# Keys of tokens and context projected in one pass, and a new order of tasks in a software-pipelined two-layer attention kernel

## The chip, the cores and the metric

The kernel runs on one core of a Trainium2 chip. The metric is the device time of one execution in microseconds (us), lower is better. One sequence after another goes through the core, 32 in all.

## The reference

Two layers over a batch of 32. Cut to what matters:

```
x (32, 256, 256), ctx (32, 77, 256), mask (32, 77); all float32; 16 heads of 16
layer 0:  q, k, v = split(x @ w_attn + b_attn)
          ck, cv  = split(ctx @ w_attn[:, D:] + b_attn[D:])      same weights as k, v
          a_self  = merge(softmax(causal(q k^T / 4)) v) @ w_o + b_o
          a_cross = merge(softmax(q ck^T / 4 + mask) cv) @ w_o + b_o
          n = LN(x + 0.5 (a_self + a_cross));  h = LN(n + gelu(n @ w_fc) @ w_m)
layer 1:  X = h + softmax(h ctx^T / 16) ctx
          out = relu(X @ W1^T + b1) @ W2^T + b2 + X
```

## The kernel before

Each sequence passes through seven stages (ages 0 to 6). The program is unrolled: `body` of each engine is called 38 times (32 + `DEPTH`), and in body i a line `do(a, step, ...)` works on sequence i - a, if there is one. So the five lists of `do` lines are the order of the work, written out by hand as a table, one list for each engine; engines meet through semaphores alone, and an engine may be a body ahead of another. `TURNS` says in which order the uses take the six PSUM banks (bank 0 to 2: scores; 3 to 5: the rest; "o": the attention's products), and `take` makes TensorE wait for the use before.

The part around the change:

- `load_x` (SP) brings the channel-major x and context; `project` (TensorE) makes, in three steps, the keys of the tokens, the keys of the context and the queries, for two groups of eight heads each. `project_high` (ScalarE) writes the bf16 first part with bias into `qk_p`, `project_rest` (VectorE) the float32 rest into `qk_r`, `project_mid` (ScalarE) the second and `project_low` (GpSimd) the third part. Three bf16 parts stand for one float32 value.
- `stack` holds, for one sequence, [102 rows, 16 heads, 589 columns] in bf16: six slots of 16 rows with pairs of parts of Q and K, two rows of the mask, four of the row maxima. There are two buffers, so the stack of sequence n can only be filled when the last scores of n-2 have been taken: `stack_middle`, `stack_high` and `stack_lowest` wait for `t_ready` of n-2, then for `qk_mid`, `qk_hi`, `qk_low` of n. `spread` issues the copies, all from SP's queue and within SBUF: 5 for the first parts (and one for the mask rows), 3 for the middle, 2 for the lowest.
- `row_scores` m = 0 to 17 (TensorE) computes scores by rows for the maxima; m = 0 waits for all copies of that sequence: `stack_hi`, `stack_mid`, `stack_low`. `mask_rows` and `row_max` (VectorE) take the maxima; `max_transposes`, `max_high`, `max_low`, `max_rows` carry them into the stack.
- `numerators` q, n (TensorE; four quads of heads, five banks each) computes the scores again, transposed; their last bank is `numerators, 3, 4`, and each bank increments `t_ready`. `exps` (ScalarE), `clear_masked` and `split` (GpSimd), `products` (TensorE), `norm` and `add_parts` (VectorE) finish the attention.
- `att_transposes`, `output_projection`, `n_transposes`, `up`, `down`, `h_transposes`, `scores2`, `p2_transposes`, `products2`, `relu_in`, `relu_out` are the later matmuls, float32 all of them.

In the first body `stack_lowest` also issues, behind its copies, the constant rows of the stack and the 14 loads of the other weights.

The waits that matter here, on SP and on TensorE:

```
def stack_middle(s):
    wait(sp, t_ready, T_BANKS * (s.n - 1))
    sp.wait_ge(qk_mid, s.n + 1)
    spread(s, 1, PLACES[1], stack_mid)
...
pe.wait_ge(stack_hi, 16 * HI_LOADS * (s.n + 1))
pe.wait_ge(stack_mid, 16 * MID_LOADS * (s.n + 1))
pe.wait_ge(stack_low, 16 * LOW_LOADS * (s.n + 1))
```

Of the kernel before, what the change touches and what calls it, by code (L numbers as in the profile page):

```python
# [15 lines left out]
P = 128  # L16
# [28 lines left out]


# [13 lines left out]
    0: (("num", 0, 2), ("num", 3, 2), ("num", 6, 2), ("num", 7, 2), ("num", 9, 2), ("row", 3, 1), ("num", 13, 2),  # L60
        ("num", 15, 2), ("row", 7, 1), ("row", 8, 1), ("row", 10, 1), ("row", 13, 1), ("row", 16, 1)),
    1: (("num", 1, 2), ("num", 4, 2), ("row", 0, 1), ("num", 8, 2), ("num", 10, 2), ("row", 4, 1), ("num", 14, 2),
        ("row", 6, 1), ("num", 17, 2), ("num", 19, 2), ("row", 11, 1), ("row", 14, 1), ("row", 17, 1)),
    2: (("num", 2, 2), ("num", 5, 2), ("row", 1, 1), ("row", 2, 1), ("num", 11, 2), ("num", 12, 2), ("row", 5, 1),
        ("num", 16, 2), ("num", 18, 2), ("row", 9, 1), ("row", 12, 1), ("row", 15, 1)),
    3: (("project", 0, 0), ("value", 1, 1), ("h_t", 0, 4), ("scores2", 0, 4), ("up", 2, 3), ("up", 3, 3)),
    4: (("va", 0, 5), ("att_t", 0, 3), ("project", 2, 0), ("n_t", 0, 3), ("up", 1, 3), ("p2_t", 0, 4),
        ("value", 0, 0)),
    5: (("project", 1, 0), ("out_proj", 0, 3), ("relu_in", 0, 5), ("relu_out", 0, 5), ("up", 0, 3), ("down", 0, 3)),
# [20 lines left out]
def build(nc, x, xT, ctx_t, ctxT, mask, w_qk, b_qk, w_v, b_v, w_o, b_o, w_fc, b_fc, w_m, b_m,  # L90
          g1r, g1, be1r, be1, g2, be2, w1T, b1, w2T, b2, out):
    ctx = ExitStack()
    with ctx:
# [34 lines left out]
        xTs = [sb(f"xTs{p}", [P, KC, S]) for p in range(2)]  # L128
        cTs = [sb(f"cTs{p}", [P, KC, SE]) for p in range(2)]
# [134 lines left out]
        def _(sp):  # L264
            def load_x(s):
                if not isinstance(s.n, int) or s.n >= 2:
                    sp.wait_ge(v_ready, 2 * (s.n - 1))
                    sp.dma_start(xTs[s.par][:, :, :], xT[s.n]).then_inc(x_in[s.par], 16)
                    sp.dma_start(cTs[s.par][:, :, :], ctxT[s.n]).then_inc(x_in[s.par], 16)
# [21 lines left out]
            def stack_high(s):  # L291
                wait(sp, t_ready, T_BANKS * (s.n - 1))
                if s.n == 0:
                    sp.wait_ge(dve_clear, 1)
                    sp.wait_ge(pool_clear, 1)
                if s.n == 1:
                    sp.wait_ge(pool_clear, 3)
                sp.dma_start(stack[s.par][ROW_MASK:ROW_MASK + 2, :, COL_C:COLS],
                             mask_dram[s.n].rearrange("r (o c) -> r o c", o=1).broadcast_to([2, H, SE])
                             ).then_inc(stack_hi, 16)  # L300
                sp.wait_ge(qk_hi, 6 * (s.n + 1))
                spread(s, 0, PLACES[0], stack_hi)
# [18 lines left out]
            sp.dma_start(xTs[0][:, :, :], xT[0]).then_inc(x_in[0], 16)  # L321
# [3 lines left out]
            sp.dma_start(cTs[0][:, :, :], ctxT[0]).then_inc(x_in[0], 16)  # L325
            sp.dma_start(wv[:, :, :], w_v).then_inc(wv_in, 16)
            sp.dma_start(xTs[1][:, :, :], xT[1]).then_inc(x_in[1], 16)
            sp.dma_start(cTs[1][:, :, :], ctxT[1]).then_inc(x_in[1], 16)
# [28 lines left out]
            def body(age):  # L357
# [19 lines left out]
        def _(pe):  # L377
            pe.wait_ge(wqk_in, 32)

            def released(use, idx, n):  # L380
# [7 lines left out]
                if use == "project":  # L388
                    return qk_rest, 6 * n + 2 * idx + 2
# [42 lines left out]
            def project(s, step):  # L432
                if step == 0:
                    pe.wait_ge(x_in[s.par], 32 * (s.half + 1))
                take(s, "project", step)
                dst = at("project", step)
# [16 lines left out]
            def values(s, step):  # L453
# [4 lines left out]
                if step == 0:  # L458
                    for t in range(TB):
                        for k in range(KC):  # L460
                            mm = nc.tensor.matmul(dst[:, t * D:(t + 1) * D], xTs[s.par][:, k, t * P:(t + 1) * P], wv[:, k, :],  # L461
                                                  start=t == 0 and k == 0, stop=k == KC - 1, skip_group_check=True)
                else:
                    for k in range(KC):
                        mm = nc.tensor.matmul(dst[0:SE, 0:D], cTs[s.par][:, k, :], wv[:, k, :], start=k == 0,  # L465
# [203 lines left out]
            def body(age):  # L669
# [6 lines left out]
                do(4, down, 2)  # L676
                do(5, products2)
                do(2, numerators, 0, 0)
                do(2, numerators, 0, 1)
                do(4, down, 3)  # L680
                do(2, numerators, 0, 2)
                do(3, att_transposes)
                do(2, numerators, 0, 3)
                do(2, numerators, 0, 4)
                do(1, values, 1)
                do(2, numerators, 1, 0)
                do(2, numerators, 1, 1)
                do(1, row_scores, 0)
                do(0, project, 1)
                do(1, row_scores, 1)  # L690
                do(0, project, 2)
                do(2, numerators, 1, 2)
                do(2, numerators, 1, 3)
                do(1, row_scores, 2)
                do(3, output_projection)
                do(2, numerators, 1, 4)
                do(2, numerators, 2, 0)
                do(4, h_transposes)
                do(2, numerators, 2, 1)
                do(2, products, 0, 0)  # L700
                do(1, row_scores, 3)
                do(1, row_scores, 4)
                do(2, products, 0, 1)
                do(2, numerators, 2, 2)
                do(5, relu_in)
                do(2, numerators, 2, 3)
                do(2, numerators, 2, 4)
                do(1, row_scores, 5)
                do(4, scores2)
                do(3, n_transposes)  # L710
                do(2, numerators, 3, 0)
                do(1, row_scores, 6)
                do(5, relu_out)
                do(2, numerators, 3, 1)
                do(1, row_scores, 7)
                do(2, products, 1, 0)
                do(2, products, 1, 1)
                do(2, numerators, 3, 2)
                do(3, up, 0)
                do(2, numerators, 3, 3)  # L720
                do(1, row_scores, 8)
                do(2, numerators, 3, 4)
                do(3, up, 1)
                do(1, row_scores, 9)
                do(2, products, 2, 0)
                do(2, products, 2, 1)
                do(3, up, 2)
                do(1, row_scores, 10)
                do(1, row_scores, 11)
                do(3, down, 0)  # L730
                do(1, row_scores, 12)
                do(3, down, 1)
                do(1, row_scores, 13)
                do(4, p2_transposes)
                do(1, row_scores, 14)
                do(2, products, 3, 0)
                do(1, row_scores, 15)
                do(2, products, 3, 1)
                do(1, row_scores, 16)
                do(3, up, 3)  # L740
                do(1, row_scores, 17)
                do(0, values, 0)
                do(1, max_transposes)

# [3 lines left out]
        def _(act):  # L748
            act.wait_ge(wqk_in, 32)

            def project_high(s, step):
                which, col, width = ((1, COL_K, S), (1, COL_C, SE), (0, COL_Q, S))[step]
# [4 lines left out]
                for g in range(GROUPS):  # L757
                    nc.scalar.activation(qk_p[:, 0, g, col:col + width], src[:, g * width:(g + 1) * width], ACT.Identity,  # L758
                                         bias=bqk[:, which, g:g + 1]).then_inc(qk_hi, 1)

            def project_mid(s):
                act.wait_ge(qk_rest, 6 * (s.n + 1))
# [112 lines left out]
            def body(age):  # L875
# [5 lines left out]
                do(0, project_high, 0)  # L881
# [3 lines left out]
                do(2, exps, 0, 3)  # L885
                do(2, exps, 0, 4)
                do(3, att_out)
                do(2, exps, 1, 0)
                do(1, value_high, 1)
                do(0, project_high, 1)  # L890
                do(2, exps, 1, 1)
                do(4, normalise, 1)
# [4 lines left out]
                do(2, exps, 2, 0)  # L897
                do(2, exps, 2, 1)
                do(4, h_out)
                do(2, exps, 2, 2)  # L900
                do(3, normalise, 0)
                do(5, relu)
# [4 lines left out]
                do(0, project_mid)  # L907
                do(2, exps, 3, 1)
                do(2, exps, 3, 2)
                do(4, exps2)  # L910
                do(2, exps, 3, 3)
                do(2, exps, 3, 4)
                do(3, gelu, 0)
                do(1, value_mid)
                do(3, gelu, 1)
                do(3, gelu, 2)
                do(4, normalise2)
                do(4, p2_out)
                do(3, gelu, 3)
                do(1, max_high)  # L920
                do(0, value_high, 0)
# [4 lines left out]
        def _(dve):  # L926
# [27 lines left out]
            def project_rest(s, step):  # L954
                which, col, width = ((1, COL_K, S), (1, COL_C, SE), (0, COL_Q, S))[step]
                if step == 0:
                    wait(dve, qk_low, s.n)
                dve.wait_ge(qk_hi, 6 * s.n + 2 * step + 2)
                src = at("project", step)
                for g in range(GROUPS):  # L960
                    v.scalar_tensor_tensor(qk_r[:, g, col:col + width], src[:, g * width:(g + 1) * width],  # L961
# [134 lines left out]

# [221 lines left out]
```

## Time and profile before

| | |
|---|---|
| median of 3 runs | 1470.28 us (1467.14 to 1471.97) |
| the profiled execution: time, span | 1471.84 us, 1470.1 us |
| TensorE busy (matmul, weight load) | 1392.6 us (95%), 1213.0 us (83%) |
| VectorE, ScalarE, GpSimd busy | 1112.2 us (76%), 941.3 us (64%), 1024.1 us (70%) |
| mean granted clock of TensorE | 0.973 |
| stack copies per sequence | 10, and 1 for the mask rows |

Busy is the time in which an engine executes something. A matmul record's end is modelled and overlaps the next, so the time of a group is best read from its start to the start of the next group. A float32 matmul stands as two records. The granted clock is a share of 2.4 GHz. L600 is a line of the kernel before. "SPq" is SP's queue: the time there is that of issuing a DMA, not of its transfer; the share of the DMA engines can exceed 1 where packets overlap in one engine.

### The profile page before, as it was taken

The page shows a single profiled execution, that of the slowest core. Times are in us where ns is not written, and L with a number is a line of the kernel's source. Part 1 is how long each engine was busy: PE and PEld are TensorE (multiplying, and loading weights), DVE is VectorE, ACT ScalarE, POOL GpSimd, SP SyncE. Part 2 cuts the span into 40 slices and gives each one's busy share as a digit, 9 for nine tenths or more (in the row PEclk, how much of TensorE's full clock was granted, in tenths as well). Part 3 has the DMA queues.
Part 4 walks back from the last instruction along what each step waited for, and adds up shares of the span by engine and source line. Part 5 has one row for each costly group of instructions (what it writes and reads, how often), then busy time and mean ns, then how long its engine had stood idle before and what let it go on. Part 6 is the DMA issues. An engine that isn't in the chain of part 4 may idle for free.

```text
span 1470.1 us, 34964 instructions
## 1 busy us (share of the span) xinstructions
PE 1392.6 (95%) x13572; PEld 1213.0 (83%) x13572; DVE 1112.2 (76%) x2638; ACT 941.3 (64%) x1921; POOL 1024.1 (70%) x561
## 2 busy tenths in 40 slices
PE   3569999999999999999999999999999999999986
PEld 2457888888888888888888888888888888887775
DVE  4577877878887787888877878887778888877541
ACT  1235776666677666667776666677666667775652
POOL 5168777777886777778777777886777778776750
PEclk7688999999999999999999999999999999999998
DMA  6954545666554466655445666554466655445000
GB/s 96 156 63 53 64 58 71 79 80 65 59 70 65 63 80 79 80 54 68 66 66 66 80 80 70 57 69 62 62 79 80 80 54 68 67 56 57 21 20 14
DMA packets 111363, 98.37 MB, mean 67 GB/s; under 512 B 11008, under 2 KB 89824, under 8 KB 110944
## 3 DMA queue, kind: packets, MB, share of 16 engines
q1 hardware_dynamic: 111200, 96.15, 51.4%
q8 instruction: 108, 1.77, 0.7%
q14 instruction: 55, 0.45, 0.2%
HBM read 28.72 MB, written 8.40 MB: 25 GB/s over the span
## 4 chain that ended last, share of the span: by engine, by line
PE 89%; DVE 4%; DMA 3%; ACT 1%; issue 1%; POOL 1%; SPq 1%; DVEq 0%; ACTq 0%; POOLq 0%
PE bank L600 15%; PE bank L612 14%; PE o_bank L559 9%; PE bank L440 8%; PE bank L461 4%; PE bank L655 4%; PE bank L526 4%; PE bank L665 4%; PE bank L533 4%; PE bank L489 4%; PE bank L581 4%; PE bank L567 3%; PE bank L501 3%; DMA stack<-mTl 2%; PE bank L465 2%; PE bank L529 2%
## 5 line engine op out<-in xcount | busy, mean ns | idle before, releaser
L1202 POOL TENSOR_TENSOR pf<-pf 128x2560 f16<-128x2560 f32 x128 | 570.5, 4457 | 6.1 <-ACT pf L803 0.6
L803 ACT ACTIVATE pf<-bank 128x512 f32<-128x512 f32 (+1 forms) x640 | 350.1, 593 | 92.8 <-PE bank L533 47.0
L1007 DVE TENSOR_REDUCE mx<-bank 128x2 f32<-128x512 f32 (+3 forms) x576 | 362.9, 650 | 19.6 <-PE bank L501 16.0
L1196 POOL TENSOR_SCALAR_AFFINE_SELECT pf<-pf 128x1024 f32<-128x1024 f32 x128 | 140.0, 1094 | 307.2 <-ACT pf L803 307.2
L600 PE MATMUL bank<-nT,wfc 128*128 128x256 f32 x1024 | 249.3, 387 | 1.1 <-DVE o_sb L1088 1.1
L612 PE MATMUL bank<-wm,hid 128*128 128x256 f32 x1024 | 245.4, 383 | 0.0
L988 DVE TENSOR_TENSOR bank<-bank,causal 128x256 f32<-128x256 f32 (+1 forms) x384 | 192.9, 518 | 62.1 <-PE bank L489 58.6
L612 PEld LDWEIGHTS bank<-wm,hid 128*128 128x128 f32 x1024 | 187.2, 190 | 22.1
L600 PEld LDWEIGHTS bank<-nT,wfc 128*128 128x128 f32 x1024 | 185.1, 191 | 21.7 <-issue 1.4
L837 ACT ACTIVATE hid<-bank,bfc 128x256 f32<-128x256 f32 x256 | 106.1, 469 | 102.1 <-PE bank L600 101.7
L559 PE MATMUL o_bank<-vp,pf 128*128 128x49 bf16 (+1 forms) x5120 | 163.6, 185 | 0.9 <-POOL pf L1202 0.9
L559 PEld LDWEIGHTS o_bank<-vp,pf 128*128 128x128 bf16 (+3 forms) x5120 | 155.0, 97 | 4.3 <-POOL pf L1202 1.5
L1027 DVE TENSOR_TENSOR tmp<-o_bank,rden 128x192 f32<-128x192 f32 x512 | 148.1, 355 | 4.4
L440 PE MATMUL bank<-xTs,wqk 128*128 128x256 f32 x512 | 123.5, 385 | 7.5 <-DMA cTs<-in_ctx_chan 7.5
L1035 DVE TENSOR_REDUCE att<-tmp 128x128 f32<-128x768 f32 x128 | 120.3, 940 | 0.1
L961 DVE SCALAR_TENSOR_TENSOR qk_r<-bank,bqk,qk_p 128x256 f32<-128x256 f32 (+1 forms) x192 | 71.7, 416 | 53.5 <-ACT qk_p L758 53.5
L758 ACT ACTIVATE qk_p<-bank,bqk 128x256 bf16<-128x256 f32 (+1 forms) x192 | 71.0, 422 | 61.5 <-DMA stack<-qk_p 53.5
L440 PEld LDWEIGHTS bank<-xTs,wqk 128*128 128x128 f32 x512 | 94.1, 194 | 18.8 <-issue 7.5
L526 PE MATMUL bank<-stack 102*128 102x256 bf16 x512 | 89.7, 277 | 13.4 <-DMA stack<-mTl 10.9
L489 PE MATMUL bank<-stack 98*128 98x256 bf16 x512 | 93.8, 275 | 4.4 <-DVE mx L1007 3.6
L1206 POOL TENSOR_TENSOR rstd<-ve,half_pow 128x2 f32<-128x2 f32 x64 | 44.7, 699 | 72.9 <-DVE nmu L1064 72.9
L533 PE MATMUL bank<-stack 102*77 102x256 bf16 x512 | 89.4, 275 | 3.5 <-DVE mx L1007 2.3
(100 smaller groups left out, 2342.9 us busy)
## 6 DMA issues: line engine op xcount, KB each, us to landing
stack<-qk_p SPq DMA_DIRECT2D x128, 166.5 KB, 7.3
stack<-qk_p SPq DMA_DIRECT2D x64, 294.5 KB, 5.0
stack<-qk_p SPq DMA_DIRECT2D x128, 128.0 KB, 6.1
xTs<-in_x_chan SPq DMA_DIRECT2D x32, 256.0 KB, 2.5
xt<-in_x_tok SPq DMA_DIRECT2D x32, 256.0 KB, 3.3
out<-o_sb SPq DMA_DIRECT2D x32, 256.0 KB, 3.4
cTs<-in_ctx_chan SPq DMA_DIRECT2D x32, 77.0 KB, 2.5
ct<-in_ctx_tok SPq DMA_DIRECT2D x32, 77.0 KB
```

The lines of the kernel that those rows point to most:

```text
L440: mm = nc.tensor.matmul(dst[:, g * width:(g + 1) * width], wqk[:, k, which, g, :], src[s.par][:, k, :], start=g == 0 and k == 0, stop=k == ...
L489: mm = nc.tensor.matmul(o[:, a, :], st[0:R, h, COL_Q + P:COL_Q + S], st[0:R, h, COL_K:COL_K + S], start=a == 0, stop=a == 1, skip_group_ch ...
L526: mm = nc.tensor.matmul(t[:, e * S:(e + 1) * S], st[0:ROWS, h, COL_K:COL_K + P], st[0:ROWS, h, COL_Q:COL_Q + S], start=first, stop=last, s ...
L533: mm = nc.tensor.matmul(t[0:SE, e * S:(e + 1) * S], st[0:ROWS, h, COL_C:COLS], st[0:ROWS, h, COL_Q:COL_Q + S], start=first, stop=last, ski ...
L559: mm = nc.tensor.matmul(ob[:, qb, u * HV:(u + 1) * HV], w, vp[s.par][0:rows, blk, QH * q + h4, :], start=first, stop=False, skip_group_che ...
L600: mm = nc.tensor.matmul(dst[:, e * S:(e + 1) * S], wfc[:, k, f * P:(f + 1) * P], nT[:, k, :], start=e == 0 and k == 0, stop=k == KC - 1, s ...
L612: mm = nc.tensor.matmul(dst[:, t * D:(t + 1) * D], hid[:, f, t * P:(t + 1) * P], wm[:, f, :], start=f == 0 and t == 0, stop=f == FC - 1, s ...
L803: nc.scalar.activation(dst, src, ACT.Exp, scale=HD ** -0.5).then_inc(t_done, 1)
L988: v.tensor_tensor(o, o, later, ALU.add).then_inc(s_masked, 1)
L1007: v.tensor_reduce(dst, src, AX_X, ALU.max, negate=True).then_inc(s_done, 1)
L1027: ins = v.tensor_tensor(tmp[:, t, :, :, e, :], src.rearrange("p h (d k) -> p h d k", k=V_PARTS), rb, ALU.mult)
L1202: g.tensor_tensor(low(pf[q][:, :]), pf[q][:, :], high(pf[q][:, :]), ALU.subtract).then_inc(pl_ready, 1)
```

## The change

- Context and token channels are loaded as one tile `xcs` (256 + 77 columns). `project` steps 0 and 1 make the keys of tokens and context together, one group of heads each, 333 columns wide; step 2 makes the queries as before. `project_high` and `project_rest` follow: four instructions each instead of six.
- All five lists and `TURNS` are in another order. The copies to the stack (`stack_middle`, `stack_lowest`, `stack_high`) and row scores 0 to 3 are done at age 0 instead of 1; `numerators 0, 0` and `0, 1` at age 1 instead of 2; `att_transposes` at 2 instead of 3. `p2_transposes` goes to age 5 and `relu_out` to age 6.

```diff
+PROJECTS = ((1, (0,), COL_K, S + SE), (1, (1,), COL_K, S + SE), (0, (0, 1), COL_Q, S))
+PROJECTED = (1, 2, 4)
...
 def project(s, step):
     if step == 0:
-        pe.wait_ge(x_in[s.par], 32 * (s.half + 1))
+        pe.wait_ge(x_in[s.par], 16 * (s.half + 1))
     take(s, "project", step)
-    which, src, width = ((1, xTs, S), (1, cTs, SE), (0, xTs, S))[step]
-    for g in range(GROUPS):
+    which, groups, _, width = PROJECTS[step]
+    for e, g in enumerate(groups):
         for k in range(KC):
-            mm = nc.tensor.matmul(dst[:, g * width:(g + 1) * width], wqk[:, k, which, g, :], src[s.par][:, k, :],
-                                  start=g == 0 and k == 0, stop=k == KC - 1, skip_group_check=True)
+            mm = nc.tensor.matmul(at("project", step)[:, e * width:(e + 1) * width], wqk[:, k, which, g, :],
+                                  xcs[s.par][:, k, 0:width], start=e == 0 and k == 0, stop=k == KC - 1,
                                  skip_group_check=True)
...
 # SP's list
 do(0, load_x)
-do(1, stack_middle)
-do(1, stack_high)
 do(2, max_rows)
-do(1, stack_lowest)
-do(3, load_context)
 do(2, load_tokens)
+do(4, load_context)
+do(0, stack_middle)
+do(0, stack_lowest)
 do(6, store)
+do(0, stack_high)
...
 # TensorE's list, two of its places
+do(0, row_scores, 0)
+do(0, row_scores, 1)
```

The order that results, at three places.

**SP's queue in one body.** `stack<-qk_p` are the copies to the stack (16x8x1178, 16x16x256 and 16x16x333 are their three forms), `mTh` and `mTl` the rows of maxima. Before:

```order
L288 DMA stack<-qk_p 16x8x1178
L288 DMA stack<-qk_p 16x16x256
L288 DMA stack<-qk_p 16x16x333
L298 DMA stack<-mask_scratch 2x16x77
L288 DMA stack<-qk_p 16x8x1178
L288 DMA stack<-qk_p 16x16x256 x2
L288 DMA stack<-qk_p 16x16x333 x2
L284 DMA stack<-mTh 2x16x256
L284 DMA stack<-mTl 2x16x256
L288 DMA stack<-qk_p 16x16x256
L288 DMA stack<-qk_p 16x16x333
```

With the change:

```order
L289 DMA stack<-qk_p 16x8x1178
L289 DMA stack<-qk_p 16x16x256
L289 DMA stack<-qk_p 16x16x333
L289 DMA stack<-qk_p 16x16x256
L289 DMA stack<-qk_p 16x16x333
L320 DMA out<-o_sb 128x512
L299 DMA stack<-mask_scratch 2x16x77
L289 DMA stack<-qk_p 16x8x1178
L289 DMA stack<-qk_p 16x16x256 x2
L289 DMA stack<-qk_p 16x16x333 x2
L270 DMA xcs<-in_xc_chan 128x666
L285 DMA stack<-mTh 2x16x256
```

The two lowest copies moved ahead of the first parts, and the rows of maxima of sequence i-1 stand behind all copies of sequence i.

**TensorE where the last numerators of a sequence stand** (L533 or L532, 77x256, is their last form; L495 or L494 are row scores, L600 or L599 `up`, L559 or L558 `products`). Before:

```order
L533 MATMUL bank<-stack 77x256 x2
L495 MATMUL bank<-stack 128x128 x4
L533 MATMUL bank<-stack 77x256 x2
L600 MATMUL bank<-nT,wfc 128x256 x4
L495 MATMUL bank<-stack 128x128 x4
L559 MATMUL o_bank<-vp,pf 128x49 x40
```

With the change:

```order
L532 MATMUL bank<-stack 77x256 x2
L494 MATMUL bank<-stack 128x128 x8
L599 MATMUL bank<-nT,wfc 128x256 x4
L494 MATMUL bank<-stack 128x128 x4
L599 MATMUL bank<-nT,wfc 128x256 x4
L558 MATMUL o_bank<-vp,pf 128x49 x16
```

The last numerators stand ahead of row scores 9 now, and earlier in the body.

**TensorE at the end of the body** (L510 or L509 are the transposes of the maxima, L461 or L460 `values`; L489 or L488, 128x256, are row scores 0 to 7). Before:

```order
L600 MATMUL bank<-nT,wfc 128x256 x4
L501 MATMUL bank<-stack 128x77 x4
L461 MATMUL bank<-wv,xTs 128x256 x4
L510 MATMUL o_bank<-ident,mx 72x128 x2
L440 MATMUL bank<-xTs,wqk 128x256 x4
L612 MATMUL bank<-wm,hid 128x256 x4
```

With the change:

```order
L500 MATMUL bank<-stack 128x77 x10
L558 MATMUL o_bank<-vp,pf 128x49 x40
L611 MATMUL bank<-wm,hid 128x256 x4
L460 MATMUL bank<-wv,xcs 128x256 x4
L509 MATMUL o_bank<-ident,mx 72x128 x2
L488 MATMUL bank<-stack 128x256 x4
L599 MATMUL bank<-nT,wfc 128x256 x4
L488 MATMUL bank<-stack 128x256 x2
L611 MATMUL bank<-wm,hid 128x256 x4
```

Row scores 0 and 1 of the body's new sequence follow the transposes directly. From the last numerators to them TensorE now has `up` 0 to 2, `down` 0 and 1, `values` 0, products of two quads, row scores 9 to 17 and the transposes.

## Rows read from the trace of the kernel before

**Rows 1.** The page, busy time of TensorE, its share and records

```profile
PE 1392.6 (95%) x13572; PEld 1213.0 (83%) x13572; DVE 1112.2 (76%) x2638; ACT 941.3 (64%) x1921; POOL 1024.1 (70%) x561
```

**Rows 2.** Windows, one stretch of the middle: busy per engine, granted clock, DMA share

```profile
600.00:800.00 200.00, 199.92 (x2012) 176.51 (x2010) 161.36 (x387) 136.74 (x281) 145.62 (x82) 1.00 0.58 73
```

**Rows 3.** Timeline of TensorE in one body: start, length, line, what

```profile
605.06 0.38 PE L501 MATMUL bank<-stack 98*128 98x77 bf16 x6
605.27 1.96 PE L612 MATMUL bank<-wm,hid 128*128 128x256 f32 x8
...
622.24 1.01 PE L440 MATMUL bank<-cTs,wqk 128*128 128x77 f32 x8
623.09 0.39 PE L489 MATMUL bank<-stack 98*128 98x256 bf16 x2
...
640.06 0.38 PE L533 MATMUL bank<-stack 102*77 102x256 bf16 x2
640.28 1.89 PE L600 MATMUL bank<-nT,wfc 128*128 128x256 f32 x8
642.01 0.39 PE L495 MATMUL bank<-stack 98*128 98x128 bf16 x4
642.24 1.18 PE L559 MATMUL o_bank<-vp,pf 128*128 128x49 bf16 x40
643.26 0.46 PE L600 MATMUL bank<-nT,wfc 128*128 128x256 f32 x1
...
664.27 0.38 PE L489 MATMUL bank<-stack 98*128 98x256 bf16 x2
664.49 1.01 PE L440 MATMUL bank<-cTs,wqk 128*128 128x77 f32 x8
```

**Rows 4.** Timeline of SP's queue in the same body

```profile
640.48 1.90 SPq L288 DMA_DIRECT2D stack<-qk_p  x3
...
657.41 1.28 SPq L288 DMA_DIRECT2D stack<-qk_p  x2
```

**Rows 5.** The DMA issues of the page: count, KB each, median us to landing

```profile
stack<-qk_p SPq DMA_DIRECT2D x128, 166.5 KB, 7.3
stack<-qk_p SPq DMA_DIRECT2D x64, 294.5 KB, 5.0
stack<-qk_p SPq DMA_DIRECT2D x128, 128.0 KB, 6.1
...
out<-o_sb SPq DMA_DIRECT2D x32, 256.0 KB, 3.4
```

**Rows 6.** Windows behind the copies' issue and in a later load: DMA share, GB/s last

```profile
650.00:655.00 5.00, 5.00 (x75) 4.52 (x72) 3.79 (x10) 1.21 (x3) 3.94 (x3) 1.00 1.25 98
...
662.50:664.00 1.50, 1.50 (x12) 1.16 (x11) 1.40 (x6) 1.50 (x5) 0.92 (x1) 1.00 0.90 321
```

**Rows 7.** Timeline of ScalarE, same body

```profile
657.99 0.84 ACT L758 ACTIVATE qk_p<-bank,bqk 128x256 bf16<-128x256 f32 x2 [1.13 <-DMA stack<-qk_p]
```

**Rows 8.** Waits from 400 to 1200 us: total, times, longest

```profile
ACT qk_p L758 <- DMA stack<-qk_p: 23.4, 19, 1.6
```

**Rows 9.** Timeline of TensorE behind two waits of the ends

```profile
110.61 1.03 PE L526 MATMUL bank<-stack 102*128 102x256 bf16 x4 [5.52 <-DMA stack<-mTl]
...
1447.89 1.11 PE L567 MATMUL bank<-ident,nhat 128*128 128x128 f32 x4 [4.30 <-ACT nhat L820]
```

**Rows 10.** Windows behind those two waits: the clock is the third last

```profile
109.40:116.10 6.70, 5.49 (x24) 4.12 (x25) 0.00 (x0) 3.22 (x7) 2.58 (x2) 0.50 0.36 62
...
1447.40:1450.70 3.30, 2.81 (x9) 2.45 (x10) 0.00 (x0) 1.46 (x3) 0.00 (x0) 0.50 0.00 0
```

**Rows 11.** Timeline of the fill, SP and TensorE

```profile
32.65 0.59 SPq L354 DMA_DIRECT2D wfc<-in_w_fc  x1
...
42.16 0.63 PE L489 MATMUL bank<-stack 98*128 98x256 bf16 x2
...
44.88 0.44 SPq L354 DMA_DIRECT2D bmb<-in_b_m  x1
```

More of the change, by code:

```diff
@@ L125, in build @@
         mask_p = sb("mask_p", [B, 2, SE], BF16)
-        xTs = [sb(f"xTs{p}", [P, KC, S]) for p in range(2)]
-        cTs = [sb(f"cTs{p}", [P, KC, SE]) for p in range(2)]
+        xcs = [sb(f"xcs{p}", [P, KC, S + SE]) for p in range(2)]
         xt = [sb(f"xt{p}", [P, TB, D]) for p in range(2)]
@@ L464, in values @@
                     for k in range(KC):
-                        mm = nc.tensor.matmul(dst[0:SE, 0:D], cTs[s.par][:, k, :], wv[:, k, :], start=k == 0,
+                        mm = nc.tensor.matmul(dst[0:SE, 0:D], xcs[s.par][:, k, S:S + SE], wv[:, k, :], start=k == 0,
                                               stop=k == KC - 1)
@@ L675, in body @@
                 do(0, project, 0)
[L676 to L680, printed above, removed]
                 do(2, numerators, 0, 2)
-                do(3, att_transposes)
+                do(5, p2_transposes)
                 do(2, numerators, 0, 3)
                 do(2, numerators, 0, 4)
-                do(1, values, 1)
+                do(0, project, 1)
                 do(2, numerators, 1, 0)
+                do(1, row_scores, 4)
@@ L698, in body @@
+                do(1, row_scores, 5)
+                do(1, row_scores, 6)
+                do(3, output_projection)
+                do(2, numerators, 2, 2)
+                do(2, numerators, 2, 3)
+                do(2, products, 0, 0)
+                do(2, numerators, 2, 4)
                 do(4, h_transposes)
[L699 to L702, printed above, removed]
                 do(2, products, 0, 1)
-                do(2, numerators, 2, 2)
+                do(2, numerators, 3, 0)
@@ L705, in body @@
+                do(2, numerators, 3, 1)
+                do(1, values, 1)
+                do(2, numerators, 3, 2)
+                do(1, row_scores, 7)
+                do(1, row_scores, 8)
                 do(5, relu_in)
-                do(2, numerators, 2, 3)
-                do(2, numerators, 2, 4)
-                do(1, row_scores, 5)
+                do(2, products, 1, 0)
+                do(2, numerators, 3, 3)
+                do(2, products, 1, 1)
+                do(3, n_transposes)
@@ L709, in body @@
                 do(4, scores2)
[L710 to L718, printed above, removed]
+                do(2, numerators, 3, 4)
+                do(1, row_scores, 9)
+                do(1, row_scores, 10)
                 do(3, up, 0)
-                do(2, numerators, 3, 3)
@@ L740, in body @@
-                do(3, up, 3)
-                do(1, row_scores, 17)
                 do(0, values, 0)
                 do(1, max_transposes)
+                do(0, row_scores, 0)
+                do(0, row_scores, 1)
+                do(3, up, 3)
+                do(0, row_scores, 2)
+                do(3, down, 2)
+                do(2, att_transposes)
+                do(0, row_scores, 3)
+                do(1, numerators, 0, 0)
+                do(1, numerators, 0, 1)
+                do(3, down, 3)
@@ L751, in project_high @@
             def project_high(s, step):
-                which, col, width = ((1, COL_K, S), (1, COL_C, SE), (0, COL_Q, S))[step]
+                which, groups, col, width = PROJECTS[step]
                 if step == 0:
@@ L954, in project_rest @@
             def project_rest(s, step):
-                which, col, width = ((1, COL_K, S), (1, COL_C, SE), (0, COL_Q, S))[step]
+                which, groups, col, width = PROJECTS[step]
                 if step == 0:
                     wait(dve, qk_low, s.n)
-                dve.wait_ge(qk_hi, 6 * s.n + 2 * step + 2)
+                dve.wait_ge(qk_hi, 4 * s.n + PROJECTED[step])
                 src = at("project", step)
-                for g in range(GROUPS):
-                    v.scalar_tensor_tensor(qk_r[:, g, col:col + width], src[:, g * width:(g + 1) * width],
+                for e, g in enumerate(groups):
+                    v.scalar_tensor_tensor(qk_r[:, g, col:col + width], src[:, e * width:(e + 1) * width],
                                            bqk[:, which, g:g + 1], qk_p[:, 0, g, col:col + width],
```

204 lines of the change are left out of this document (98 added, 106 removed).

## The prediction

> **What bounds the kernel now.** I read the busy totals first, then the windows of the middle, then the order of time on TensorE and on SP's queue for one body, and last the bandwidth windows. TensorE is busy for 95% of the span [rows 1], and in the middle for all of it, at full clock [rows 2]. A body, from one projection of the context's keys to the next, takes 664.49 - 622.24 = 42.25 us [rows 3], and nothing waits. So in the middle the time is TensorE's work, and every gap put into it counts in full; the ends of the program, where the pipeline fills and drains, hold the rest.
>
> Behind this stands a hidden resource: the copies that put the parts of Q and K in the stack. The reader should see three things. SP starts the middle parts at 640.48 [rows 4], right behind TensorE's last group of numerators at 640.06 [rows 3], which frees the other half of the double buffer: that is the wait on `t_ready`. The DMA engines are then full (share 1.25, 98 GB/s) [rows 6]. And ScalarE, which waits for the first parts to land, goes on at 657.99 [rows 7]: 17.5 us after the first issue, for 8 copies. It has that wait in every one of the 19 bodies of a stretch of 800 us, up to 1.6 us long [rows 8], so the 17.5 us hold everywhere. Today the row scores that read the stack come at 664.27 [rows 3], 23.8 us after the release. The lowest parts, issued behind the rows of maxima at 657.41 [rows 4], just land in time.
>
> **The change, part by part.**
>
> *Keys together.* Per body, eight records of 77 columns (622.24 to 623.09, 0.85 us) and eight of 256 columns for the token keys (a group of eight of that form runs 640.28 to 642.01, 1.73 us) [rows 3] become eight of 333 columns (each float32 matmul is recorded as two). No such form is in the trace. Its ends are 1.73 us (as 256 columns) and 2.58 us (nothing saved); I take it by columns, 1.73 x 333/256 = 2.25. It saves 0.33 us per body of TensorE, 32 x 0.33 = **-10.6 us** (0 to -27). ScalarE and VectorE each issue two instructions fewer; they are not the bound, so that counts as nothing. Even if it were uncovered it could not hurt.
>
> *The stack's copies against the new order.* Before, body i sends the stack of sequence i-1 and the first row scores of i-1 read it in body i, but the copies are released by the last numerators of the body before. Now the release is still the last numerators of i-2, in body i, while row scores 0 of sequence i stand near the end of the same body. Between the two stand on TensorE: six float32 groups (up 0 to 2, down 0 and 1, values 0) at 1.73 = 10.4; products of two quads at 1.02 (642.24 to 643.26) = 2.0; row scores 9 to 11 at 0.23 (642.01 to 642.24), 12 to 17 with their 32 matmuls at 0.21 for six (605.06 to 605.27) [rows 3], and the transposes of the maxima at 0.2, together 2.0. That is 14.4, and 14.5 us with the few ns between groups. So the slack falls from 23.8 to **14.5 us**.
>
> What must fit in it grows. Between release and row scores SP now issues three middle copies, two lowest, the store, the mask rows and five first copies. The eight old copies and the mask need 17.5 us. The two lowest (166.5 + 128.0 KB [rows 5], 302,000 bytes) at the 98 GB/s of the burst [rows 6] add 3.1; its ends are 0 and the 5 us that such a copy takes by itself. The store (256 KB [rows 5]) at 321 GB/s [rows 6] adds 0.8. Sum 21.5 us (17.5 to 24). TensorE stands at row scores 0 for 21.5 - 14.5 = **7.0 us in each body** (3.0 to 9.5). The cycle is closed: release, copies, row scores, 27.4 us of TensorE's work, next release; so nothing later can win it back. It holds for bodies 2 to 31, 30 of them: **+210 us**.
>
> What is queued behind that wait? Three up and down groups and the first numerators of the next sequence. Those need the maxima's rows, which SP issues behind the first copies. They go out about 16 us after the release and their packets queue behind the burst and a load of 333 KB (1 us): landed at about 24 us, wanted at 21.5 + 4.8 = 26.3. No second wait, with 2 us to spare.
>
> *The clock.* After waits of this size the trace shows the low level. TensorE stood 5.52 us until 110.61 and 4.30 us until 1447.89 [rows 9]; the granted clock was 0.50 from 109.4 to 116.1 and from 1447.4 to 1450.7 [rows 10], that is 1.2 instead of 2.4 GHz, for 5.5 and 2.9 us after it resumed. Half of that time is lost: 2.8 and 1.4, mean 2.1 us. The waits here are longer than both, and float32 groups stand right behind, so I take **2.1 us per body, +63 us** (0 to 2.8 each). The Trainium skill, "TensorE: Matmul & The Clock Gate", section "HAM oscillation — how this bites in real kernels", describes a loop whose wait for a DMA puts each turn back to the low clock; by that rule the term is paid in all 30.
>
> *The fill.* In the first body the lowest copies still carry the constant rows and the 14 weight loads behind them; these leave from 32.65 to 45.3 [rows 11]. The first parts now stand behind them. Before, row scores 0 ran at 42.16 [rows 11]. Now six issues follow 45.3, and 0.9 MB queue behind 3 MB of weights: about 60. The second stack's copies start some 20 us later too. In return four row scores run a body earlier. I take **+20 us** (+5 to +35). The extra body that the end of a sequence now needs holds under 2 us of TensorE's work and I cost it at nothing: the dependent chain at the end is the same.
>
> *Everything else in the order.* VectorE, ScalarE and GpSimd are at 64 to 76% and will be less pressed in a longer body, so I give their new orders nothing; the cover is the wait itself. If the copies were fast, that cover would be gone, and 1 us per body (32 us) could appear.
>
> **Sum.** The profiled execution took 1471.84 us, 1.6 above the median of 1470.28. 1471.84 - 10.6 + 210 + 63 + 20 = 1754; I say **1752** against the median. Copies at their low end and no clock loss give 1471.8 - 10.6 + 90 + 5 = 1556; all terms at their high end 1471.8 - 0 + 285 + 84 + 35 = 1876.
>
> **Rivals.**
> 1. *The wait is there, the clock stays up.* The level need not fall at each wait. 1754 - 63 = 1691. Against: each of the longest waits in the trace was followed by the low level. Chance 0.18.
> 2. *A shorter wait*, the lowest copies nearly free in the stream: 3 to 4 us per body, hardly any clock loss, about 1471.8 - 10.6 + 105 + 10 = 1576. For it: the bytes are only 20% more. Against: share over 1 during the whole burst. Chance 0.07.
> 3. *Worse: a second wait* for the maxima's rows behind the burst, from the point where they land later than 26.3 us after the release. The trace has this very wait at 110.61, for `mTl`. 2 to 4 us more per body: about 1840. Chance 0.08.
> 4. *Faster: the copies are hidden.* The mechanism is the rate of the copies at SP's queue; it decides at 14.5 us, for which 2.07 MB would have to go at over 140 GB/s. Then the K term and an earlier first scan remain: 1471.8 - 10.6 - 5 = 1456. For it: the engines did move 321 GB/s in one window [rows 6]. Against: that was in packets of 2 KB, and the stack's run at 98. The Trainium skill, "DMA: Bandwidth & Descriptors", section "Why small descriptors are slow (HBM only)", says that transfers within SBUF do not suffer from small descriptors; by its measured 341 GB/s for 1 MB the burst would last some 6 us and this rival would win. The trace disagrees: 1.5 MB within SBUF [rows 5] took 17.5 us. Chance 0.07.
>
> That the change does not do what it says (projection merged, but all copies still a body early) is ruled out by SP's order in front of this text.
>
> **Numbers.** Forecast 0.60 and rivals 1, 2, 3 are all slower: 0.93, less 0.02 that a small wait and the saving cancel: slower 0.91. Faster 0.07. A measurement of this kernel can tell 0.3%, 4.4 us, from no change; within that 0.02. The range must hold the forecast and rival 1 with their unknown copy and fill terms, and leave out rivals 2 and 4 and most of 3: 1600 to 1815.
>
> **What would show it.** Right: a group "PE bank L488 <- DMA stack" (or mask rows) of about 7 us, 30 times; TensorE's share near 80%; body about 51 us; granted clock 0.5 in one window of each body; first row scores near 60 us; ScalarE's first-part copy without its wait on DMA. Projection records of 333 columns at 0.28 us each. Wrong: row scores 0 of sequence i start directly behind the maxima's transposes, or the copies land within 15 us of their release.

## The result, and the profile after

The changed kernel takes 1741.85 us (median of 4 runs, 1739.29 to 1743.86), the kernel before 1468.71 us in the same comparison: a ratio of 1.186, with an interval of 1.184 to 1.188. It is slower by 273 us; the forecast was 1752 us. All ratios in this document are of fast runs: one of the ten executions of run 10 took 1792 us at a mean granted clock of 0.744 and is left out.

The page, busy time of each engine:

```profile
PE 1455.9 (84%) x13316; PEld 1222.0 (70%) x13316; DVE 1098.2 (63%) x2574; ACT 930.3 (53%) x1857; POOL 1022.8 (59%) x561
...
PEclk7668989999999999999999999999999999999999
```

Against [rows 1], TensorE issues 256 records fewer and yet is busy for 63 us more, while its share falls from 95 to 84%. Both are one story: it stands, and then it runs slowly. Of the chain that ended last these lines say at what:

```profile
PE 54%; DMA 25%; SPq 13%; issue 2%; DVE 2%; ACT 2%; POOL 1%; DVEq 0%; ACTq 0%; POOLq 0%
DMA stack<-qk_p 25%; SPq L289 10%; PE bank L438 7%; PE bank L611 7%; PE bank L599 7%; PE bank L488 4%; PE o_bank L558 4%; PE bank L664 3%; PE bank L532 3%; PE bank L525 3%; PE bank L654 3%; PE bank L580 3%; PE bank L566 2%; PE bank L528 2%; PE bank L627 2%
```

and of the waits by length in total, with their number and the longest:

```profile
PE bank L488 <- DMA stack<-qk_p: 228.0, 31, 33.5
```

Before, TensorE was 89% of the chain and DMA 3%. Now a quarter of the span runs over the copies to the stack. The wait has 31 cases; the longest, 33.5 us, is the first sequence's, and the other 30 share 194.5 us, 6.5 us each. One body of it, on TensorE and then on SP's queue (as in [rows 4]):

```profile
460.83 0.38 PE L532 MATMUL bank<-stack 102*77 102x256 bf16 x2
...
475.63 0.38 PE L509 MATMUL o_bank<-ident,mx 128*72 128x128 f32 x2
482.64 1.03 PE L488 MATMUL bank<-stack 98*128 98x256 bf16 x4 [6.63 <-DMA stack<-qk_p]
483.48 3.62 PE L599 MATMUL bank<-nT,wfc 128*128 128x256 f32 x8
486.88 0.63 PE L488 MATMUL bank<-stack 98*128 98x256 bf16 x2
487.32 2.00 PE L611 MATMUL bank<-wm,hid 128*128 128x256 f32 x8
...
489.82 0.60 PE L525 MATMUL bank<-stack 102*128 102x256 bf16 x4
```

```profile
461.25 4.25 SPq L289 DMA_DIRECT2D stack<-qk_p  x5
465.55 0.60 SPq L320 DMA_DIRECT2D out<-o_sb  x1
466.20 0.32 SPq L299 DMA_DIRECT2D stack<-mask_scratch  x1
466.55 3.54 SPq L289 DMA_DIRECT2D stack<-qk_p  x5
470.14 0.61 SPq L270 DMA_DIRECT2D xcs<-in_xc_chan  x1
476.45 0.67 SPq L285 DMA_DIRECT2D stack<-mTh  x1
```

The last numerators start at 460.83, SP begins at 461.25, and row scores 0 (L488, the first that read the new stack) run at 482.64: 21.4 us. TensorE came to them at about 475.9, 14.7 us after the copies began. The first float32 group behind the wait (L599) takes 3.40 us to the next record where the same group takes 1.73 [rows 3]. The windows over the wait and behind it show why; the third last number is the granted clock, the next the DMA share:

```profile
475.90:482.50 6.60, 0.11 (x2) 0.00 (x0) 0.41 (x1) 0.37 (x1) 0.00 (x0) 0.86 1.16 156
...
482.60:487.40 4.80, 4.76 (x15) 3.61 (x16) 1.45 (x3) 0.27 (x1) 0.00 (x0) 0.50 0.14 31
```

The mean of 0.86 over the wait says that the clock fell while TensorE stood. It is still low for 4.8 us after TensorE resumes, which loses 2.4 us; before, the middle ran at 1.00 [rows 2]. The body, from one pair of transposes of the maxima to the next, lies between 50.8 and 51.5 us through the middle (42.25 before).

In the fill the row scores of sequence 0 start at 53.22 us (before 42.16 [rows 11]) and the first transposes of the maxima at 78.28 (before 65.02):

```profile
53.22 1.44 PE L488 MATMUL bank<-stack 98*128 98x256 bf16 x6 [33.48 <-DMA stack<-qk_p]
```

### The profile page after: what moved, and what is told of

Its sections match the earlier page's. It is cut to its first block, busy times and chain, and to the rows that moved or that the text cites. A ratio compares the mean times of both kernels' runs of the same rounds, so it can differ in the third digit from the quotient of the medians.

```text
span 1740.9 us, 34292 instructions
## 1 busy us (share of the span) xinstructions
PE 1455.9 (84%) x13316; PEld 1222.0 (70%) x13316; DVE 1098.2 (63%) x2574; ACT 930.3 (53%) x1857; POOL 1022.8 (59%) x561
## 4 chain that ended last, share of the span: by engine, by line
PE 54%; DMA 25%; SPq 13%; issue 2%; DVE 2%; ACT 2%; POOL 1%; DVEq 0%; ACTq 0%; POOLq 0%
DMA stack<-qk_p 25%; SPq L289 10%; PE bank L438 7%; PE bank L611 7%; PE bank L599 7%; PE bank L488 4%; PE o_bank L558 4%; PE bank L664 3%; PE bank L532 3%; PE bank L525 3%; PE bank L654 3%; PE bank L580 3%; PE bank L566 2%; PE bank L528 2%; PE bank L627 2%
## 5 line engine op out<-in xcount | busy, mean ns | idle before, releaser
L1006 DVE TENSOR_REDUCE mx<-bank 128x2 f32<-128x512 f32 (+3 forms) x576 | 356.1, 648 | 17.6 <-PE bank L500 15.0
L488 PE MATMUL bank<-stack 98*128 98x256 bf16 x512 | 111.9, 328 | 238.7 <-DMA stack<-qk_p 228.0
L599 PE MATMUL bank<-nT,wfc 128*128 128x256 f32 x1024 | 296.8, 442 | 0.6 <-ACT nT L828 0.5
L611 PE MATMUL bank<-wm,hid 128*128 128x256 f32 x1024 | 253.9, 392 | 0.0
L488 PEld LDWEIGHTS bank<-stack 98*128 98x128 bf16 x512 | 50.6, 113 | 272.9 <-DMA stack<-qk_p 202.4
L599 PEld LDWEIGHTS bank<-nT,wfc 128*128 128x128 f32 x1024 | 217.5, 223 | 34.2 <-ACT nT L828 0.8
L558 PE MATMUL o_bank<-vp,pf 128*128 128x49 bf16 (+1 forms) x5120 | 168.7, 185 | 4.3 <-DVE tmp L1026 3.0
L558 PEld LDWEIGHTS o_bank<-vp,pf 128*128 128x128 bf16 (+3 forms) x5120 | 160.8, 97 | 15.1 <-issue 3.9
L438 PE MATMUL bank<-xcs,wqk 128*128 128x256 f32 (+1 forms) x512 | 150.0, 428 | 7.2 <-DMA bqk<-in_b_qk 7.2
L438 PEld LDWEIGHTS bank<-xcs,wqk 128*128 128x128 f32 x512 | 96.3, 199 | 29.1 <-DMA bqk<-in_b_qk 7.1
L1185 POOL TENSOR_TENSOR qk_p<-qk_r,qk_p 128x1178 bf16<-128x1178 f32 x32 | 72.6, 2270 | 40.0 <-ACT qk_p L763 40.0
L757 ACT ACTIVATE qk_p<-bank,bqk 128x256 bf16<-128x256 f32 (+1 forms) x128 | 58.4, 510 | 59.4 <-PE bank L438 59.4
L532 PE MATMUL bank<-stack 102*77 102x256 bf16 x512 | 89.3, 276 | 0.4 <-DVE mx L1006 0.4
```

The source lines that it names most:

```text
L438: mm = nc.tensor.matmul(at("project", step)[:, e * width:(e + 1) * width], wqk[:, k, which, g, :], xcs[s.par][:, k, 0:width], start=e == 0 ...
L488: mm = nc.tensor.matmul(o[:, a, :], st[0:R, h, COL_Q + P:COL_Q + S], st[0:R, h, COL_K:COL_K + S], start=a == 0, stop=a == 1, skip_group_ch ...
L532: mm = nc.tensor.matmul(t[0:SE, e * S:(e + 1) * S], st[0:ROWS, h, COL_C:COLS], st[0:ROWS, h, COL_Q:COL_Q + S], start=first, stop=last, ski ...
L558: mm = nc.tensor.matmul(ob[:, qb, u * HV:(u + 1) * HV], w, vp[s.par][0:rows, blk, QH * q + h4, :], start=first, stop=False, skip_group_che ...
L599: mm = nc.tensor.matmul(dst[:, e * S:(e + 1) * S], wfc[:, k, f * P:(f + 1) * P], nT[:, k, :], start=e == 0 and k == 0, stop=k == KC - 1, s ...
L611: mm = nc.tensor.matmul(dst[:, t * D:(t + 1) * D], hid[:, f, t * P:(t + 1) * P], wm[:, f, :], start=f == 0 and t == 0, stop=f == FC - 1, s ...
```

## The experiments

The theory: the copies need 21.4 us from their release, the new order leaves TensorE 14.7, and the low clock behind the wait costs its own 2.4 us per body. Three other causes of the slowdown are possible: the new lists block the engines against each other; sending early collides with other traffic; the merged projection is dear.

**1. The merged projection alone.** The changed kernel's steps with the old lists and bank turns:

```diff
 # lists of all five engines and TURNS as before
+PROJECTS = ((1, (0,), COL_K, S + SE), (1, (1,), COL_K, S + SE), (0, (0, 1), COL_Q, S))
```

> The merged projection alone, with the lists, the bank turns and the copies of the kernel before. If the K term is sized right, TensorE's body shrinks by 0.33 us and the time falls by 10.6 us against before, to about 1458 us, with no waits in the middle. If 333 columns cost more than by columns (up to 2.58 us for the eight records), the time is that of before. If the slowdown came from the merged projection at all, this run is slower than before.

Measured: 1466.27 us, ratio 0.9984 (0.9971 to 0.9997). So it is not the merged projection that is slow, but it gave 2.4 us and not 10.6. Its bodies in the middle take about 42.1 us, with small waits of TensorE's weight loads for the rows of maxima (9.3 us in 19 bodies). The eight records were costed well (four of 333 columns take 1.13 us from start to start, so 2.26 for eight), yet the body got only 0.15 to 0.2 us shorter in this order, and 0.25 in the new one (next run).

**2. Three stack buffers.** The lists stay new; only the release moves, from the numerators of n-2 to those of n-3:

```diff
-stack = [sb(f"stack{p}", [ROWS, H, COLS], BF16) for p in range(2)]
+stack = [sb(f"stack{p}", [ROWS, H, COLS], BF16) for p in range(3)]
 def stack_middle(s):
-    wait(sp, t_ready, T_BANKS * (s.n - 1))
+    wait(sp, t_ready, T_BANKS * (s.n - 2))
```

(likewise in the two others; `stack[s.par]` becomes `stack[s.n % 3]`, and GpSimd clears the third buffer at the start)

> The changed kernel with three stack buffers in place of two, so that the copies of sequence n wait for the numerators of n-3 and not of n-2; everything else as it is. Copies theory: the release is early, the copies start when their parts are ready, and the wait of 6.5 us at row scores 0 and the low clock behind it go in all bodies: body 42 to 43 us, time 1450 to 1490 us. Rival, that the rate of the copies alone sets the body whatever their release, or that the new lists block each other: the body stays above 48 us and the time above 1650 us.

Measured: 1482.55 us, ratio 1.0098 (1.0073 to 1.0123). The windows of the middle:

```profile
600.00:800.00 200.00, 200.00 (x2027) 173.13 (x2026) 161.21 (x387) 139.29 (x281) 155.12 (x84) 1.00 0.55 71
```

TensorE is never idle, the clock is 1.00 and every body from the sixth on takes 42.0 us. The same lists, the same early sending and the same bytes cost nothing once the release is early: this rules out the first two as the cause here. What is left over before, 14 us, is fill: clearing a third buffer delayed the third parts of sequence 0 (31.07 us, before 23.96), the first row scores came at 63.83 and the first transposes of the maxima at 88.78 (before 65.02). The shorter bodies and a shorter drain give part of that back.

**3. The wait filled with work.** 30 matmuls per sequence whose results nobody reads, between the transposes of the maxima and row scores 0:

```diff
+for _ in range(30):
+    nc.tensor.matmul(ob[:, 1, 400:512], ident[:, :], ident[:, 0:112], start=True, stop=True,
+                     skip_group_check=True)
```

> The changed kernel with 30 float32 matmuls of 112 columns (about 6.4 us at the high level) between the transposes of the maxima and row scores 0 of each sequence from 2 on; they write columns of PSUM that nobody reads, so they add work and no result. If the clock term is its own (low level because TensorE stood), the granted clock stays at 1.00 in the middle, the body falls by some 2.1 to 2.5 us to about 48.8 us and the time by 65 to 75 us, to about 1670 us, though TensorE does more work. If the low level costs nothing here or comes from elsewhere, the time stays at 1742 us or rises.

Measured: 1674.83 us, ratio 1.1403 (1.1368 to 1.1437), 67 us less than the changed kernel, for 60 more records in each body. The windows:

```profile
600.00:800.00 200.00, 199.88 (x1981) 176.57 (x1980) 139.18 (x332) 118.08 (x239) 130.21 (x70) 1.00 0.53 61
```

The clock stays at 1.00 and the body is 48.7 us in most cases (up to 48.97). The 60 records take the place of the wait, 6.9 us, and do not shorten it. The low level behind the wait is therefore a cost of its own, about 2.5 us per body. The Trainium skill tells the same of a loop that waits for a DMA in each turn ("TensorE: Matmul & The Clock Gate", "HAM oscillation — how this bites in real kernels"). The changed kernel's trace agrees: 0.50 behind the wait, as above.

**4. Fewer bytes.** The lowest parts are copied for sequences 0 and 1 only:

```diff
 sp.wait_ge(qk_low, s.n + 1)
-spread(s, 2, PLACES[2], stack_low)
+if s.n < 2:
+    spread(s, 2, PLACES[2], stack_low)
```

> The changed kernel without the copies of the lowest parts from sequence 2 on (left out: the third bf16 part of Q and K stays that of sequence 0 or 1), 294 KB of 1767 KB a sequence. Copies theory: the wait at row scores 0 falls by the 3.1 us that these bytes take at 98 GB/s, from 6.5 to about 3.4 us, and the low clock shrinks or goes with it; time 1590 to 1650 us. Rival, that issue time on SP's queue sets the landing: 2 of 12 issues less, 1.3 us, and a time of about 1700 us.

Measured: 1602.34 us, ratio 1.0909 (1.0867 to 1.0952). The wait, from 400 to 1200 us, in this run and then in the changed kernel:

```profile
PE bank L490 <- DMA stack<-qk_p: 56.8, 17, 3.8
```

```profile
PE bank L488 <- DMA stack<-qk_p: 104.3, 16, 6.9
```

3.3 instead of 6.5 us: 3.2 us for 302,000 bytes, so 94 GB/s, near the rate of [rows 6], and more than the 1.3 us of issue. The body now has two lengths, about 45 and 47 us, with waits of nearly one size; the difference is whether the clock falls. Two bodies in a row, behind waits of 3.30 and 3.34 us:

```profile
533.60:538.30 4.70, 4.70 (x28) 4.06 (x29) 2.98 (x6) 1.78 (x3) 0.00 (x0) 1.00 0.32 92
...
579.60:582.80 3.20, 3.20 (x9) 2.50 (x9) 1.25 (x3) 0.00 (x0) 0.00 (x0) 0.50 0.33 94
```

The first of the two takes 45.5 us, the second 47.2.

**5. Weights behind the first stack.**

```diff
 # stack_lowest, sequence 0: constant_rows() and other_weights() taken out
+# stack_high, sequence 0: both behind spread(s, 0, PLACES[0], stack_hi)
```

> The changed kernel with the constant rows and the 14 weight loads of the first body issued behind the first parts of sequence 0 instead of ahead of them. Fill term as measured: the first row scores come at 40 to 43 us instead of 53, and the time falls by some 10 us from 1742 to about 1732 us, if the second stack's copies do not now wait for the weights; if they do, the gain is given back one body later and the time stays at 1740 us. The body in the middle stays at 51.2 us.

Measured: 1730.75 us, ratio 1.1785 (1.1746 to 1.1824): 11 us less. The first row scores come at 40.84 us in place of 53.22, and the middle is unchanged. That is the fill term by itself.

**6. The store behind the first parts.**

```diff
-do(6, store)
 do(0, stack_high)
+do(6, store)
```

> The changed kernel with the store of the output behind the first parts on SP's queue instead of ahead of them. Copies theory with the price of the sum (256 KB at 321 GB/s, 0.8 us): the wait of 6.5 us falls to 5.7 us, 30 times, and the time by some 20 to 30 us to about 1717 us. Rival, that the copies do not go in the order of their issue and every byte in the window counts: no change, as the store still lies in it.

Measured: 1731.24 us, ratio 1.1788 (1.1756 to 1.1821): 11 us less, half of what was expected. The wait fell to 6.15 us (98.5 us for 16), 0.4 us and not 0.8, and the body by less than the wait (mostly 51.0 to 51.4 us): part of what the wait gave, the clock took. In one body of this run TensorE waited 5.76 us and resumed at 474.79:

```profile
474.80:480.80 6.00, 6.00 (x18) 4.58 (x19) 2.54 (x6) 1.52 (x3) 0.00 (x0) 0.50 0.27 84
```

It runs at the low level for 6.1 us after it resumes (to 480.9), against 4.8. Of the 11 us, 2.8 are fill (first transposes of the maxima at 75.45 in place of 78.28). The bodies together give 7.7: 3.9 of them the first six, and 2.7 two later ones (49.2 and 50.5 us). Why the store counts for half of its price is not settled. The expectation took it that transfers go in the order of their issue; from 461 to 482.6 us of the changed kernel 2.76 MB moved, while copies and store are 2.07, so later loads share the stretch.

**7. Row scores 0 to 3 in the next body.** The copies stay in the first body:

```diff
 do(0, project, 0)
+do(1, row_scores, 0)
+do(1, row_scores, 1)
+do(1, row_scores, 2)
+do(1, row_scores, 3)
 do(2, numerators, 0, 2)
```

(taken out at the end of the list; `TURNS` follows the new order)

> The changed kernel with row scores 0 to 3 of a sequence moved from the end of its first body to the start of the next (behind project 0), the copies left in the first body. TensorE's slack between the release and row scores 0 grows from 14.9 to about 22 us, against 21.4 us that the copies take. Copies theory: the wait of 6.5 us and the low clock go; VectorE may now hold TensorE for 1 to 2 us, as four row scores follow each other; body 42 to 44 us, time 1480 to 1530 us. Rival, that it is the early sending itself (contention, other engines): still over 1650 us.

Measured: 1850.57 us, ratio 1.2601 (1.2565 to 1.2637), slower still. The expectation failed, though not by its rival:

```profile
PE bank L521 <- DMA stack<-mTl: 73.6, 15, 5.5
```

```profile
600.51 3.28 SPq L285 DMA_DIRECT2D stack<-qk_p  x5
...
616.41 0.65 SPq L281 DMA_DIRECT2D stack<-mTl  x1
```

```profile
618.56 0.60 PE L562 MATMUL bank<-ident,att 128*128 128x128 f32 x4
623.86 1.03 PE L521 MATMUL bank<-stack 102*128 102x256 bf16 x4 [4.70 <-DMA stack<-mTl]
```

The wait on the stack has gone and another stands in its place, at the first numerators: they need the rows of maxima, which SP issues behind the burst. They were in the stack 23.4 us after the first copy's issue (600.51 to 623.86). In the changed kernel SP issues them at the same distance from the first copy (15.2 us in both), and the first numerators run 28.6 us after it (461.25 to 489.82), without a wait: the wait at row scores 0 hides them. The body is 54.6 us. In the body from 560.18 us TensorE's waits add up to 7.9 us, 4.98 for the rows of maxima and the rest short ones for VectorE, and the low level comes twice:

```profile
569.40:575.00 5.60, 5.57 (x18) 4.20 (x19) 0.00 (x0) 2.37 (x3) 0.00 (x0) 0.61 0.01 2
...
580.30:583.00 2.70, 2.68 (x7) 1.50 (x8) 1.24 (x6) 1.63 (x5) 1.30 (x2) 0.55 0.00 0
```

That is why it is slower than the changed kernel, with a shorter wait for a DMA.

**8. Three stacks, mended fill, first parts sent first.**

```diff
 # on run 2
+do(0, stack_high)
 do(0, stack_middle)
 do(0, stack_lowest)
 do(6, store)
-do(0, stack_high)
 # third buffer cleared behind project_low of sequence 0;
 # constant rows behind the first stack, weights behind the second
```

> Three stacks, and the fill mended: the first parts are sent first, the third buffer is cleared behind the third parts of sequence 0, the constant rows follow the first stack and the weights the second. The middle should be that of the run with three stacks (42.0 us, no wait). The first row scores should come at about 39 us instead of 63.8, the first transposes of the maxima at about 62 instead of 88.8 us, and the time fall from 1482.5 to about 1457 us, below the kernel before (1469). If the second stack's copies are late instead, it stays between 1465 and 1480 us.

Measured: 1521.99 us, ratio 1.0348 (1.0276 to 1.0419), a miss. The fill did what was expected (first transposes of the maxima at 59.12 us), but the middle did not: some bodies take 48 to 50 us, most others 43 to 44. TensorE's timeline in a long one:

```profile
565.38 0.54 PE L569 MATMUL o_bank<-vp,pf 128*128 128x49 bf16 x15
570.05 0.53 PE L569 MATMUL o_bank<-vp,pf 128*128 128x49 bf16 x9 [4.13 <-issue]
```

It stands in the middle of a group of products; "issue" means that it waited for nothing that the profile shows. The DMA view has two more queues than the kernel's own, q8 and q14, both named instruction. A window 4 us before TensorE goes on, and one of 150 ns just before:

```profile
q8 instruction: 1, 0.02, 23.4%
```

```profile
q14 instruction: 1, 0.01, 56.2%
```

The first window is 566.05 to 566.55: one packet of 16 KB, and 23.4% of 16 engines for 0.5 us say that it took 1.9 us. The second is 569.9 to 570.05: by the same working its packet took 1.35 us, so it ended after TensorE had gone on and cannot have released it. The packet of q8 is the one that recurs: from 480 to 1250 us TensorE has 17 such stops of more than 0.3 us, five of them 4.1 to 4.4 us long, and in each a packet of q8 starts 3.6 to 4.2 us before TensorE goes on. Behind a long stop the clock is low too (0.57 from 570.1 to 576.8 us), so the body loses more than the 4 us. The ten copies were issued from 554.25 to 566.1, in one go.

**9. Three stacks, the copies in the changed kernel's order, late weights.**

```diff
 # on run 8
-do(0, stack_high)
 do(0, stack_middle)
 do(0, stack_lowest)
 do(6, store)
+do(0, stack_high)
```

(The constant rows and the weights move along, behind the first parts, which now come last.)

> Three stacks with the copies in the order of the changed kernel (middle, lowest, store, first), the third buffer cleared late, constant rows behind the first stack and weights behind the second. If the waits of the run that sends the first parts first (TensorE standing at no semaphore for 4 us in every third body) come from a copy burst that falls on its products, they are gone here as in the first run with three stacks: body 42.0 us. The first transposes of the maxima should come at about 64 us in place of 88.8, and the time at about 1458 us, 0.7% below before. If those waits come from the late weights or the mended fill, they stay and the time is over 1500 us.

Measured: 1465.02 us (12 runs), ratio 0.9974 (0.9962 to 0.9985). All bodies of the middle take 42.0 us, and the stops at no semaphore are gone, with the weights just as late. So the stops belong to the order and place of the burst. The first transposes of the maxima come at 65.15 us. The time is 7 us over the expected 1458: the next three bodies, 52.7, 39.6 and 44.4 us, have waits of the fill (among them 7.08 us for the rows of maxima and 3.68 at products), where run 2 had 47.5, 37.9 and 41.2.

**10. The old lists with three stacks.**

> The lists and bank turns of the kernel before, with the merged projection, three stacks, and the weights behind the second stack. The middle should run at 42.0 us a body without the small waits on the copies that the merged projection alone had (42.12), which is 4 us less; the fill is that of before or some us shorter. About 1460 us. If the new lists are what shortens fill and drain, this run is slower than the one with them by their gain, 5 us; if the lists are worth nothing once the wait is gone, the two are equal.

Measured: 1461.99 us (median of nine runs), ratio 0.9970 (0.9957 to 0.9983). It does not differ from run 9 by more than the intervals. Its bodies and its fill are not shown here. Without the wait, the new lists and the old ones are worth the same to within 0.1 to 0.2%.

## Why the prediction was right

*Release, copies, slack.* The step that carries the forecast held in each number: 21.5 us for the copies were 21.4, 14.5 us of slack were 14.7, and 7.0 us of wait were 6.5, in 30 bodies. Runs 2 and 4 show the cause: an earlier release removes the wait, fewer bytes shorten it at the predicted rate. One term inside the 21.5 us was mis-sized: the store was priced at 0.8 us and run 6 shows 0.4, so that the total came so near is in part luck.

*The clock.* Taken at 2.1 us per body from two waits of the ends, it measured 2.4 by the window and 2.5 by run 3. The rival in which the clock stays up did not come.

*Keys together.* This term was mis-sized: 0.25 us per body in place of 0.33, so 8 us and not 10.6. The records cost what was assumed; where the rest of 0.07 us stays in the body is not settled.

*The fill.* This term was mis-sized too: +20 us was taken, from row scores at 60 us. They came at 53.22, 11 us later than before, since the weights were issued by 39.35 and not by 45.3; with the first parts ahead of them, as before, some of them had taken 1.6 to 3 us to issue. Run 5 prices the step at 11 us.

*The sum as measured.* The span grew by 270.8 us. The waits are 194.5, the clock 30 x 2.5 = 75, the projection -8; that leaves 9.3 for fill and drain, and the fill's 13.3 us (78.28 - 65.02) less 4.2 us of a shorter drain (90.9 in place of 95.1 from the last transposes on) are 9.1. It closes. Against the forecast's terms the waits are 15.5 us less (194.5, not 210), fill and drain 11 less (9, not 20), the clock 12 more (75, not 63) and the saving of the projection 2.6 less. These partly cancel: the forecast of 1754 for the profiled execution was 11 us over its 1742.6. The drain, costed at nothing, got 4.2 us shorter; why is not settled.

*The rivals.* The second wait (rival 3) did not come, for the reason given: in run 7 the rows of maxima are in place 23.4 us after the first copy (24 estimated), and the changed kernel wants them 28.6 us after it. Run 7 shows that the wait was only hidden. The faster rival would have needed over 140 GB/s; the burst ran at 94. That it is the small pieces that make it slow, as rival 4 argues, is not shown: each copy also writes only 16 rows of SBUF. And the 341 GB/s there stand in the Trainium skill ("DMA: Bandwidth & Descriptors", "Measured (HBM→SBUF, 128 partitions, SWDGE, issued from GpSimd)") for loads of 1 MB from HBM into 128 partitions, so the trace of these copies does not contradict them.

*Not foreseen:* that the clock may take back part of what a shorter wait gives (run 6), and that TensorE can stand where it waits for nothing that the profile shows (run 8). Neither changed the forecast.

## What to carry to other kernels

Before a step is moved, write down for each buffer what releases it, how long its refill takes and who reads it first; the slack between release and first reader is what a new order changes, even when no engine's work does. A third buffer costs memory and takes the whole cycle away; where there is no room, keep the reader of a sequence a body behind its release. And when one wait is removed, look at once for the next transfer on the same queue: it may have been late all along.

## What the runs showed of the hardware

- The copies within SBUF ran at 93 to 98 GB/s with the engines' share at 1.0 to 1.25, in pieces of 512 to 2356 bytes (run 4 prices 302,000 of their bytes at 94 GB/s). Behind them, a load and a store of 256 KB each in pieces of 2 KB moved at 321 GB/s [rows 6]. Each copy writes 16 rows of SBUF, load and store go over 128. Whether that or the size of the pieces makes the difference was not tried.
- A wait of 6.5 us once per body put TensorE to the low level; in the body shown it stayed there for 4.8 us after it resumed. In a body of run 6 with a wait of 5.76 us it stayed there for 6.1 us, so that a shorter wait gave less than its length. Waits of 3.3 us did it in some bodies and not in others (45 and 47 us).
- TensorE can stand for 4 us at no semaphore while a burst of data copies fills the DMA engines and it works through products of 49 columns (run 8). Each of the 17 stops ended 3.6 to 4.2 us after the start of a 16 KB packet of the queue q8, named instruction. That TensorE waited for the instructions in this packet, and that the copies held it up, is argued from its place in time and from run 9, where the order of the copies was another and the stops were gone; it was not tried by itself.
